# Causal attention: which engine adds up the probabilities of the fourth head in the first half of the queries

## The chip, the cores and the metric

One core of one Trainium2 chip runs the whole program in one launch. The metric is device time in microseconds (us) per execution; lower is better. TensorE is called PE, VectorE DVE, ScalarE ACT, GpSimd POOL; SP issues DMAs.

## What is computed

The program is two sandwich blocks over x of 4 x 1024 x 128. The change is in the first one's attention: causal, 16 heads, keys and values from a latent of 32.

```python
x = x + _layernorm(_L0_attn_ref(_layernorm(x)))
x = x + _layernorm(_L0_ffn_ref(_layernorm(x)))     # a second attention, then a mixture of experts

q_blhd = jnp.einsum('bld,dhk->blhk', x_bld, Wq)
latent_bll = jnp.einsum('bld,dc->blc', x_bld, Wkv_down)
k_blhd = jnp.einsum('blc,chk->blhk', latent_bll, Wk_up)
v_blhd = jnp.einsum('blc,chk->blhk', latent_bll, Wv_up)
attn = jnp.einsum('bqhd,bkhd->bhqk', q_blhd, k_blhd) / jnp.sqrt(HD)
attn = jax.nn.softmax(jnp.where(mask, attn, neg_inf), axis=-1)
y_blhd = jnp.einsum('bhqk,bkhd->bqhd', attn, v_blhd)
return jnp.einsum('bqhd,hdo->bqo', y_blhd, Wout)
```

## The kernel before

`attend` does the causal attention in 16 steps (s0 to s15), one for each batch and group of four heads (GH = 4). Scores are made transposed: keys on the 128 partitions, up to 512 queries along a row. A step has 12 tiles, `TILES`: k=0 to 3 are the first half of the queries (ch 0) against key blocks kt 0 to 3, k=4 to 11 the second half (ch 1) against kt 0 to 7. Tiles on the diagonal (k=1, 2, 3 and k=9, 10, 11) hold 384, 256 and 128 columns.

For each tile PE makes scores (`scores`, L778, with the mask's product L782), ACT takes the exponential into `probs` (L915, four buffers), PE multiplies by the values (`values`, L800, always one tile behind), and the probabilities are added up elementwise over the tiles into `sums`, which later gives the softmax's denominators. That adding is `add_up` (L636; for k=1 a copy of the first 128 columns by a product with ones, L633, comes ahead of it). Each tile but the first of a half has one add for each head: POOL does heads 0 to 2 (`POOL_HEADS` = 3), DVE head 3. DVE does its add for tile k-1 in the middle of its work for tile k (`add_before`).

A half's end is a chain across engines. PE sums the partitions (`sum_up`, L748), DVE copies the result to `den` (L961), PE turns it (`turn_den`, L758), DVE takes the reciprocal (L968), POOL widens it (`spread`, L870, 128x512), PE turns it back (`turn_rec`, L767) and DVE multiplies the output (`divide`, L977). For the half ch 1 of step s-1 the parts are due at tiles k=2 (sum), 3 (den) and 4 (rec) of step s; for ch 0 at k=6, 7 and 8. In POOL's program `spread(s-1, 1)` stands behind the adds of k=3, and it blocks what is behind it until the reciprocal is there.

Beside that, PE makes a second product of the next step's queries and keys in row form, to find each row's maximum: 48 units (`max_unit`, L732), spread over the tiles k=0 to 7. DVE reduces each (L939 on the diagonal, L944 else) from one of four banks, `ps_w`, which units, sums and turned blocks share in order: PE may be four pieces of work ahead of DVE at most (`work_full`, `work_free`). At k=8 the maxima are turned and copied to a row (L957), and SP places them with a DMA (L681) that the next step's first scores wait for (`max_in`). s0's units run ahead of it, and s15 has none, as no step follows.

At the start of s2, s5, s8 and s11 ACT issues a DMA of 6.7 MB that blanks a quarter of the slots (L897). PE works through its instructions in order, so what it waits for at `turn_rec` or a unit holds the scores and values behind it.

```python
mine, done = (POOL_HEADS, pool_added) if j < POOL_HEADS else (GH - POOL_HEADS, dve_added)
wait_from(eng, done, added(s, k, mine) - 2 * mine + j % mine + 1)
```

Of the kernel before, what the change touches and what calls it, by code (L numbers as in the profile page):

```python
# [25 lines left out]
GH = 4  # L26
# [434 lines left out]
def attend(nc, tag, causal, q_hi_d, q_lo_d, k_hi_d, k_lo_d, v_d, y_d, scale, t, c):  # L461
# [13 lines left out]
    NCT = len(TILES)  # L475
# [5 lines left out]
    NP = 4  # L481
    NS = 3 if causal else 4
    DEN_COL = 0 if causal else HD2
    POOL_HEADS = GH - 1

    AT_SUM, AT_DEN, AT_REC = (2, 3, 4) if causal else (None, 1, 3)
    NW = 4 if causal else 3
# [18 lines left out]

        return FIRST_S[k] + max(u for u, (heads, _) in enumerate(UNITS_S[k]) if heads.start <= j < heads.stop) + 1

    ADDED = [sum(kt > 0 for _, kt in TILES[:k + 1]) for k in range(NCT)]

    def added(s, k, heads):

        return heads * (s * ADDED[-1] + (ADDED[k] if k >= 0 else ADDED[k + NCT] - ADDED[-1]))


    room = np.cumsum([0] + [2 * HALF - (max(0, (kt - 4 * ch) * P) if causal else 0) for ch, kt in TILES[:SPAN]])
# [43 lines left out]
    with ExitStack() as ctx:  # L560
# [56 lines left out]
        def add_up(eng, s, k, j):  # L617

            ch, kt = TILES[k]
            if kt == 0:  # L620
                return
            mine, done = (POOL_HEADS, pool_added) if j < POOL_HEADS else (GH - POOL_HEADS, dve_added)
            lo = first_col(ch, kt)
            eng.wait_ge(exp_done, s * NE + head_done(k, j))

            wait_from(eng, done, added(s, k, mine) - 2 * mine + j % mine + 1)
            so_far = sums[:, ch, j, :]
            if kt == 1:

                wait_from(eng, den_ready, (s - 1) * NC + ch + 1)  # L630
                so_far = probs[:, (k - 1) % NP, j, :]
                if lo > 0:
                    eng.tensor_tensor(sums[:, ch, j, 0:lo].rearrange("p (n r) -> p n r", r=R),  # L633
                                      so_far[:, 0:lo].rearrange("p (n r) -> p n r", r=R),
                                      c["ones"][:, :].unsqueeze(1).to_broadcast([P, lo // R, R]), ALU.mult)
            eng.tensor_tensor(sums[:, ch, j, lo:HALF], so_far[:, lo:HALF], probs[:, k % NP, j, lo:HALF],  # L636
                              ALU.add).then_inc(done, 1)
# [83 lines left out]
        def _(pe):  # L721
# [19 lines left out]

            def sum_up(w, bank, s, ch):

                pe.wait_ge(pool_added, added(s, ENDS[ch], POOL_HEADS))
                pe.wait_ge(dve_added, added(s, ENDS[ch], GH - POOL_HEADS))
                wait_from(pe, work_free, w - NW + 1)
                for j in range(GH):
                    last = pe.matmul(ps_w[R * j:R * j + R, bank, :], c["ones"][:, :], sums[:, ch, j, :],  # L748
                                     start=True, stop=True)
                last.then_inc(work_full, 1)  # L750
# [113 lines left out]
        @block.gpsimd  # L864
        def _(pool):
            def spread(s, ch):

                pool.wait_ge(rec_ready, s * NC + ch + 1)
                wait_from(pool, y_ready, s * NC + ch)
                pool.tensor_tensor(wide[:, :, :, :], rec[:, :, :].unsqueeze(3).to_broadcast([P, 4, GH, R]),  # L870
                                   c["ones"][:, :].unsqueeze(1).unsqueeze(1).to_broadcast([P, 4, GH, R]),
                                   ALU.mult).then_inc(wide_ready, 1)

            def step(s, buf, rnd, has_prev, has_next):
                for k in range(NCT):
                    for j in range(POOL_HEADS if causal else 0):
                        add_up(pool, s, k, j)
                    if k == AT_DEN and has_prev:
                        spread(s - 1, 1)
                    if k == ENDS[0] + 1 + AT_DEN:  # L880
                        spread(s, 0)

            for i in range(1, NB):
                fill(pool, i, filled_later)
            run_steps(step)
            spread(GROUPS - 1, 1)

        @block.scalar
        def _(act):
            def take_raw(s, ch):  # L890
                act.wait_ge(pv_done, s * NCT + ENDS[ch] + 1)
                wait_from(act, y_ready, (s - 1) * NC + ch + 1)
                nc.scalar.copy(raw[:, ch, :], ps_o[:, :]).then_inc(raw_ready, 1)

            def blank_slots(part):
                of = t["slots"][part // 2].rearrange("(q n p) w -> q p n w", q=2, p=P)[part % 2]
                act.dma_start(of, c["blank"][:, :].unsqueeze(1).to_broadcast(  # L897
                    [P, BLOCKS * SLOTS // P // 2, ROW])).then_inc(c["blanked"], 16)

            def step(s, buf, rnd, has_prev, has_next):  # L900
                if causal and s % 3 == 2 and s // 3 < 2 * HALVES:
                    blank_slots(s // 3)
                for k in range(NCT):
                    ch, kt = TILES[k]
                    lo = first_col(ch, kt)
                    wait_from(act, pv_done, s * NCT + k - NP + 1)
                    if causal:
                        last = k - NP + (TILES[k - NP][1] == 0)
                        wait_from(act, pool_added, added(s, last, POOL_HEADS))
                        wait_from(act, dve_added, added(s, last, GH - POOL_HEADS))  # L910
                    for u, (heads, cols) in enumerate(UNITS_S[k]):
                        m = s * NE + FIRST_S[k] + u
                        nh = heads.stop - heads.start
                        act.wait_ge(scores_ready, m + 1)
                        nc.scalar.activation(probs[:, k % NP, heads, cols],  # L915
                                             ps_s[:, m % NS, 0:nh * (cols.stop - cols.start)].rearrange(
                                                 "p (j n) -> p j n", j=nh),
                                             ACT.Exp, scale=scale).then_inc(exp_done, 1)
                    if k == 0 and has_prev:
                        take_raw(s - 1, 1)  # L920
                    if k == ENDS[0] + 1:
                        take_raw(s, 0)

            if not causal:
                act.wait_ge(rows_in, 16)
                for i in range(NB):
                    nc.scalar.copy(many[i][ROW_M:ROW_M + GH, :, :],
                                   rows[ROW_M:ROW_M + GH, :].rearrange("r (j n) -> r j n", j=GH)).then_inc(rows_filled, 1)
            run_steps(step)
            take_raw(GROUPS - 1, 1)  # L930

        @block.vector
        def _(dve):
# [46 lines left out]

            def add_before(s, k, has_prev):

                for j in range(POOL_HEADS, GH):
                    if k > 0:
                        add_up(dve, s, k - 1, j)
                    elif has_prev:
                        add_up(dve, s - 1, NCT - 1, j)

            def step(s, buf, rnd, has_prev, has_next):
                uses, _ = plan(has_prev, has_next)  # L990
# [31 lines left out]
            run_steps(step)  # L1022
            s, base = GROUPS - 1, work_base(GROUPS - 1) + plan(True, False)[1]
            if causal:
                for j in range(POOL_HEADS, GH):
                    add_up(dve, s, NCT - 1, j)
                take_sum(base, base % NW, s, 1)
                base += 1
# [1687 lines left out]
```

## Time and profile before

| | |
|---|---|
| median of 3 runs | 2168.88 us (2166.8 to 2172.18) |
| the profiled execution | 2151.62 us, of it span 2149.5 us |
| PE, DVE, ACT, POOL busy over the span | 82%, 72%, 52%, 37% |
| causal attention, all 16 steps | about 174 to 898 us of the span |

The profiled execution is 17 us shorter than the median of the timed runs. Busy shares are means over stages with different limits; the rows below are of the causal attention alone where a window is given. In a timeline row the columns are start in us, duration in us, engine, line, operation, output<-input, count, and in brackets the idle time ahead of it and what ended it. Records of one line that follow each other are merged, and ends overlap the next start a little.

### The profile page before, as it was taken

Reading aid. Unit: us, or ns where it says so; the run is one execution under the profiler, and the core shown is the slowest. Engines: PE = TensorE matmul, PEld = TensorE weight load, DVE = VectorE, ACT = ScalarE, POOL = GpSimd, SP = SyncE. Lnnn points to the kernel's source line nnn. Section 1 sums busy time; section 2 is a strip of 40 time slices with the busy share of each in tenths; the row PEclk is TensorE's granted clock in tenths of the full one; section 3 lists DMA queues with packets and bytes.
Section 4 is the critical chain, followed back from the end, with each engine's and each line's share of the span. In section 5 each row is a group of like instructions: output and inputs, shape, how many; then the busy total and the mean of one; then the engine's idle time right before and its main releaser. Section 6 shows DMA issues by size and latency. Waiting matters only on the chain. (4 is left out here: it accounts for less than half of the span.)

```text
span 2149.5 us, 31729 instructions
## 1 busy us (share of the span) xinstructions
PE 1771.9 (82%) x10318; PEld 924.8 (43%) x10318; DVE 1547.3 (72%) x3333; ACT 1107.1 (52%) x2172; POOL 796.6 (37%) x787
## 2 busy tenths in 40 slices
PE   5748899989899898566389998899989998879891
PEld 3325445544555454254133333333333333359891
DVE  3457888878799797268388887887778777626356
ACT  2213544444445455211057777677767776656465
POOL 0004777768677688401200001030203010315764
PEclk9767999989899899688579999999999999999996
DMA  6661392842926520247510100010001100024562
GB/s 200 229 186 40 87 185 55 152 76 71 201 50 135 98 55 11 78 147 264 182 44 26 35 25 26 25 56 25 26 25 56 36 24 18 29 64 116 144 203 78
DMA packets 143455, 192.64 MB, mean 90 GB/s; under 512 B 17345, under 2 KB 103845, under 8 KB 142912
## 3 DMA queue, kind: packets, MB, share of 16 engines
q1 hardware_dynamic: 85504, 154.77, 25.1%
q10 hardware_dynamic: 52800, 27.42, 7.9%
q0 software_dynamic: 4992, 8.48, 1.1%
q8 instruction: 81, 1.33, 0.3%
q14 instruction: 78, 0.64, 0.1%
HBM read 99.63 MB, written 92.24 MB: 89 GB/s over the span
## 5 line engine op out<-in xcount | busy, mean ns | idle before, releaser
L1339 DVE TENSOR_REDUCE f_part_max<-f_ps_m 128x2 f32<-128x1024 f32 x512 | 602.3, 1219 | 179.1 <-PE f_ps_m L1191 175.2
L1301 ACT ACTIVATE f_probs<-f_ps_s 128x512 f32<-128x512 f32 x1024 | 531.8, 603 | 209.6 <-PE f_ps_s L1220 209.0
L915 ACT ACTIVATE a_probs<-a_ps_s 128x512 f32<-128x512 f32 (+1 forms) x608 | 319.4, 575 | 385.0 <-PE a_ps_s L782 213.3
L636 POOL TENSOR_TENSOR a_sums<-a_sums,a_probs 128x512 f32<-128x512 f32 (+3 forms) x384 | 374.6, 1009 | 9.2 <-ACT a_probs L915 9.1
L1220 PE MATMUL f_ps_s<-f_q,f_k 64*128 64x512 f32 x1024 | 344.9, 479 | 18.3 <-ACT f_probs L1301 14.7
L732 PE MATMUL a_ps_w<-a_one,a_many 96*128 96x512 f32 (+3 forms) x768 | 277.7, 422 | 52.5 <-DMA a_one<-k1h 21.7
L778 PE MATMUL a_ps_s<-a_many,a_one 97*128 97x512 f32 (+1 forms) x608 | 275.8, 476 | 21.5 <-DMA a_many<-a_rows 18.1
L1220 PEld LDWEIGHTS f_ps_s<-f_q,f_k 64*128 64x128 f32 x1024 | 141.6, 189 | 340.1 <-ACT f_probs L1301 247.1
L1233 PE MATMUL f_ps_o<-f_probs,f_v 128*32 128x512 f32 x2048 | 279.6, 619 | 0.0
L939 DVE CUSTOM_DVE_ANT_0 a_masked<-a_ps_w,strip_q 128x384 f32<-128x384 f32 (+3 forms) x512 | 225.4, 485 | 64.8 <-PE a_ps_w L732 64.6
L1191 PE MATMUL f_ps_m<-f_k,f_q 63*128 63x512 f32 x1024 | 191.7, 440 | 54.3 <-DMA f_k<-k2h 29.7
L732 PEld LDWEIGHTS a_ps_w<-a_one,a_many 96*128 96x128 f32 x768 | 168.7, 221 | 105.0 <-DVE a_part_max L944 45.4
L778 PEld LDWEIGHTS a_ps_s<-a_many,a_one 97*128 97x128 f32 x608 | 125.6, 209 | 164.6 <-ACT a_probs L915 67.2
L944 DVE TENSOR_REDUCE a_part_max<-a_ps_w 128x1 f32<-128x512 f32 x256 | 166.0, 684 | 26.9 <-PE a_ps_w L732 21.5
L800 PE MATMUL a_ps_o<-a_probs,a_v 128*32 128x512 f32 (+3 forms) x1536 | 172.8, 523 | 0.2 <-ACT a_probs L915 0.2
L1938 POOL DMA_INDIRECT slots<-r_rows,r_slot x64 | 64.1, 1002 | 238.7 <-DVEq L2099 220.1
L1191 PEld LDWEIGHTS f_ps_m<-f_k,f_q 63*128 63x128 f32 x1024 | 102.3, 196 | 112.7 <-DVE f_part_max L1339 65.0
L2313 POOL DMA_INDIRECT pairs<-e_y_out,e_x_in x92 | 94.8, 1031 | 124.2 <-DVE e_y_out L2437 103.0
L636 POOL TENSOR_TENSOR a_sums<-a_probs 128x384 f32<-128x384 f32 (+1 forms) x96 | 109.4, 1153 | 78.3 <-ACT a_probs L915 78.3
L636 DVE TENSOR_TENSOR a_sums<-a_sums,a_probs 128x512 f32<-128x512 f32 (+3 forms) x128 | 128.6, 1005 | 12.0 <-ACT a_probs L915 4.3
L2637 PE MATMUL e_ps_y<-e_w2s,e_hid 128*128 128x128 f32 x736 | 92.1, 280 | 0.0
L2557 ACT ACTIVATE e_hid<-e_ps_h,e_w2s 128x256 f32<-128x256 f32 x184 | 72.2, 475 | 36.1 <-DMA e_w2s<-in_w2b 25.3
(263 smaller groups left out, 1901.1 us busy)
## 6 DMA issues: line engine op xcount, KB each, us to landing
slots<-blank ACTq DMA_DIRECT2D x4, 6695.0 KB, 47.9
a_many<-q1h SPq DMA_DIRECT2D x32, 512.0 KB, 7.0
e_w2s<-in_w2b SPq DMA_DIRECT2D x46, 258.0 KB, 2.8
q1h<-q_hi SPq DMA_DIRECT2D x16, 512.0 KB, 2.6
q1l<-q_lo SPq DMA_DIRECT2D x16, 512.0 KB, 3.8
a_many<-q1l SPq DMA_DIRECT2D x16, 512.0 KB, 9.1
y<-a_y SPq DMA_DIRECT2D x32, 256.0 KB, 2.0
m_y<-y SPq DMA_DIRECT2D x4, 2048.0 KB, 8.0
```

The costliest lines, as they stand in the source:

```text
L636: eng.tensor_tensor(sums[:, ch, j, lo:HALF], so_far[:, lo:HALF], probs[:, k % NP, j, lo:HALF], ALU.add).then_inc(done, 1)
L732: pe.matmul(ps_w[:, bank, 0:width], q, k, start=True, stop=True).then_inc(work_full, 1)
L778: last = pe.matmul(ps_s[:, m % NS, 0:n], one[buf][0:KROWS, kt * P:(kt + 1) * P], many[buf][0:KROWS, heads, ch * HALF + cols.start:ch * HAL ...
L800: last = pe.matmul(ps_o[R * j:R * j + R, lo:HALF], lhs, probs[:, k % NP, j, lo:HALF], start=kt == 0, stop=k in ENDS)
L915: nc.scalar.activation(probs[:, k % NP, heads, cols], ps_s[:, m % NS, 0:nh * (cols.stop - cols.start)].rearrange("p (j n) -> p j n", j=nh) ...
L939: dve.tensor_tensor_reduce(out=masked[:, bank, 0:width], in0=ps_w[:, bank, 0:width], in1=c["strip_q"][:, HALF - width:HALF], scale=1.0, sc ...
L944: dve.reduce_max(part_max[:, i, j, kk:kk + 1], ps_w[:, bank, 0:width], AX.X).then_inc(work_free, 1)
L1191: last = pe.matmul(ps_m[:, w % NW, jj, :], q[buf][own, pair, at], k[buf][own, pair, kk * HALF:(kk + 1) * HALF], start=True, stop=True)
L1220: pe.matmul(ps_s[:, m % NS, :], k[buf][own, j // 2, kt * P:(kt + 1) * P], q[buf][own, j // 2, ch * HALF:(ch + 1) * HALF], start=True, stop ...
L1233: last = pe.matmul(ps_o[R * j:R * j + R, :], v[buf][:, kt, j * R:(j + 1) * R], probs[:, n % NP, j, :], start=kt == 0, stop=kt == NT - 1)
L1301: nc.scalar.activation(probs[:, n % NP, j, :], ps_s[:, m % NS, :], ACT.Exp, scale=scale).then_inc(exp_done, 1)
L1339: dve.reduce_max(part_max[:, h % 2, i, 2 * pair:2 * pair + 2, kk], ps_m[:, place["max", u] % NW, :, :], AX.X).then_inc(max_taken, 1)
```

## The change

The one constant `POOL_HEADS` becomes a pair, `ON_POOL`: in the first half of the queries (ch 0) POOL adds all four heads, in the second half three as before. DVE has no adds for the tiles k=1, 2, 3 any more; its adds for k=5 to 11 stay. The counts that others wait for are worked out for each engine (`ADDS`). For kt = 1 the wait for the own earlier add is left out, as that add reads no earlier sum.

```diff
-    POOL_HEADS = GH - 1
+    ON_POOL = (GH, GH - 1)
...
+    ADDS = {"pool": np.cumsum([ON_POOL[ch] * (kt > 0) for ch, kt in TILES]).tolist(),
+            "dve": np.cumsum([(GH - ON_POOL[ch]) * (kt > 0) for ch, kt in TILES]).tolist()}
+
+    def added(s, k, on):
+
+        n = ADDS[on]
+        return s * n[-1] + (n[k] if k >= 0 else n[k + NCT] - n[-1])
...
-            mine, done = (POOL_HEADS, pool_added) if j < POOL_HEADS else (GH - POOL_HEADS, dve_added)
+            pool_heads = ON_POOL[ch]
+            on, mine, nth, done = ("pool", pool_heads, j, pool_added) if j < pool_heads \
+                else ("dve", GH - pool_heads, j - pool_heads, dve_added)
...
-            wait_from(eng, done, added(s, k, mine) - 2 * mine + j % mine + 1)
+            if kt > 1:
+                wait_from(eng, done, added(s, k, on) - 2 * mine + nth + 1)
...
-                pe.wait_ge(pool_added, added(s, ENDS[ch], POOL_HEADS))
-                pe.wait_ge(dve_added, added(s, ENDS[ch], GH - POOL_HEADS))
+                pe.wait_ge(pool_added, added(s, ENDS[ch], "pool"))
+                wait_from(pe, dve_added, added(s, ENDS[ch], "dve"))
...
-                    for j in range(POOL_HEADS if causal else 0):
+                    for j in range(ON_POOL[TILES[k][0]] if causal else 0):
                         add_up(pool, s, k, j)
...
-                for j in range(POOL_HEADS, GH):
-                    if k > 0:
-                        add_up(dve, s, k - 1, j)
-                    elif has_prev:
-                        add_up(dve, s - 1, NCT - 1, j)
+                if k == 0 and not has_prev:
+                    return
+                of, at = (s, k - 1) if k > 0 else (s - 1, NCT - 1)
+                for j in range(ON_POOL[TILES[at][0]], GH):
+                    add_up(dve, of, at, j)
```

ACT's waits ahead of reusing a buffer of `probs` change in the same way.

## Rows read from the trace of the kernel before

**Rows 1.** The page's first line.
```profile
span 2149.5 us, 31729 instructions
```
**Rows 2.** Busy time by windows: stretch, sum, then engines with counts, granted clock, DMA.
```profile
180.00:895.00 715.00, 638.93 (x3601) 343.36 (x3600) 588.68 (x1495) 334.49 (x635) 533.67 (x559) 0.91 0.45 90
```
**Rows 3.** Groups by line and shape, 0 to 900 us: busy us, mean ns | idle before.
```profile
L636 POOL TENSOR_TENSOR a_sums<-a_probs 128x384 f32<-128x384 f32 x48 | 48.8, 1016 | 0.0
...
L633 POOL TENSOR_TENSOR a_sums<-a_probs,ones 128x128 f32<-128x128 f32 x48 | 22.3, 465 | 95.9 <-ACT a_probs L915 95.9
...
L636 DVE TENSOR_TENSOR a_sums<-a_probs 128x384 f32<-128x384 f32 x16 | 17.0, 1064 | 0.0
L633 DVE TENSOR_TENSOR a_sums<-a_probs,ones 128x128 f32<-128x128 f32 x16 | 16.6, 1039 | 3.6 <-ACT a_probs L915 3.6
```
**Rows 4.** Who waited for whom, 100 to 850 us: total us, times, longest us.
```profile
PEld a_ps_w L732 <- DVE a_part_max L944: 45.4, 99, 1.5
POOL a_wide L870 <- DVEq L971: 42.1, 29, 2.7
```
**Rows 5.** Timeline of step s4, DVE's adds for the first half.
```profile
360.85 1.13 DVE L633 TENSOR_TENSOR a_sums<-a_probs,ones 128x128 f32<-128x128 f32 x1
361.90 1.08 DVE L636 TENSOR_TENSOR a_sums<-a_probs 128x384 f32<-128x384 f32 x1
...
365.95 0.42 DVE L636 TENSOR_TENSOR a_sums<-a_sums,a_probs 128x256 f32<-128x256 f32 x1
```
**Rows 6.** Timeline of step s4, PE: a unit that waits, and turn_rec.
```profile
363.64 0.33 PE L732 MATMUL a_ps_w<-a_one,a_many 96*128 96x128 f32 x1 [0.56 <-DVE a_part_max L944]
...
370.46 0.63 PE L767 MATMUL a_ps_w<-ident,a_wide 128*128 128x128 f32 x4
```
**Rows 7.** Timeline of step s4, POOL to its k=5 adds, and ACT at k=4.
```profile
357.62 0.45 POOL L633 TENSOR_TENSOR a_sums<-a_probs,ones 128x128 f32<-128x128 f32 x1 [1.65 <-ACT a_probs L915]
...
361.79 3.69 POOL L636 TENSOR_TENSOR a_sums<-a_sums,a_probs 128x256 f32<-128x256 f32 x6
...
367.69 1.05 POOL L870 TENSOR_TENSOR a_wide<-a_rec,ones 128x512 f32<-128x512 f32 x1 [2.22 <-DVEq L971]
...
367.93 1.80 ACT L915 ACTIVATE a_probs<-a_ps_s 128x512 f32<-128x512 f32 x3 [4.37 <-PE a_ps_s L778]
...
372.67 3.77 POOL L636 TENSOR_TENSOR a_sums<-a_probs 128x512 f32<-128x512 f32 x3 [3.93 <-ACT a_probs L915]
```
**Rows 8.** Timeline, first POOL add of s3, s5 and s14, and s14's turn_rec.
```profile
313.94 0.46 POOL L633 TENSOR_TENSOR a_sums<-a_probs,ones 128x128 f32<-128x128 f32 x1 [1.64 <-ACT a_probs L915]
...
399.50 0.46 POOL L633 TENSOR_TENSOR a_sums<-a_probs,ones 128x128 f32<-128x128 f32 x1 [1.65 <-ACT a_probs L915]
...
810.31 0.46 POOL L633 TENSOR_TENSOR a_sums<-a_probs,ones 128x128 f32<-128x128 f32 x1 [1.65 <-ACT a_probs L915]
...
824.68 0.63 PE L767 MATMUL a_ps_w<-ident,a_wide 128*128 128x128 f32 x4
```
**Rows 9.** Busy time by windows in s7: same columns as Rows 2.
```profile
501.00:502.00 1.00, 0.44 (x2) 0.02 (x1) 1.00 (x3) 0.60 (x1) 1.00 (x2) 1.00 0.00 0
...
505.00:506.00 1.00, 1.00 (x11) 0.41 (x9) 0.92 (x4) 0.00 (x0) 0.00 (x0) 0.50 0.00 0
```
**Rows 10.** Blanking DMA: the page's issue row, s5's issue, s6's first scores.
```profile
slots<-blank ACTq DMA_DIRECT2D x4, 6695.0 KB, 47.9
...
392.81 0.41 ACTq L897 DMA_DIRECT2D slots<-blank  x1
...
442.09 0.80 PE L778 MATMUL a_ps_s<-a_many,a_one 97*128 97x512 f32 x1 [5.03 <-DMA a_many<-a_rows]
```
**Rows 11.** Timeline of the last step, s15: POOL's adds and turn_rec.
```profile
852.02 0.46 POOL L633 TENSOR_TENSOR a_sums<-a_probs,ones 128x128 f32<-128x128 f32 x1
...
853.88 1.31 POOL L636 TENSOR_TENSOR a_sums<-a_probs 128x384 f32<-128x384 f32 x1
...
861.25 1.11 PE L767 MATMUL a_ps_w<-ident,a_wide 128*128 128x128 f32 x4 [3.14 <-POOL a_wide L870]
```

More of the change, by code:

```diff
@@ L507, in head_done @@
         return FIRST_S[k] + max(u for u, (heads, _) in enumerate(UNITS_S[k]) if heads.start <= j < heads.stop) + 1
-    ADDED = [sum(kt > 0 for _, kt in TILES[:k + 1]) for k in range(NCT)]
-    def added(s, k, heads):
-        return heads * (s * ADDED[-1] + (ADDED[k] if k >= 0 else ADDED[k + NCT] - ADDED[-1]))
+    ADDS = {"pool": np.cumsum([ON_POOL[ch] * (kt > 0) for ch, kt in TILES]).tolist(),
[3 more added lines that the diff above has]
+        return s * n[-1] + (n[k] if k >= 0 else n[k + NCT] - n[-1])
     room = np.cumsum([0] + [2 * HALF - (max(0, (kt - 4 * ch) * P) if causal else 0) for ch, kt in TILES[:SPAN]])
@@ L908, in step @@
                         last = k - NP + (TILES[k - NP][1] == 0)
-                        wait_from(act, pool_added, added(s, last, POOL_HEADS))
-                        wait_from(act, dve_added, added(s, last, GH - POOL_HEADS))
+                        wait_from(act, pool_added, added(s, last, "pool"))
+                        wait_from(act, dve_added, added(s, last, "dve"))
                     for u, (heads, cols) in enumerate(UNITS_S[k]):
@@ L1024, in _ @@
             if causal:
-                for j in range(POOL_HEADS, GH):
+                for j in range(ON_POOL[1], GH):
                     add_up(dve, s, NCT - 1, j)
```

## Prediction

> **What bounds the kernel now.** I read the page first, to see that the span is 2149.5 us [rows 1], and then the busy time by windows, to see which stretch the change can touch. It is the causal attention: in 715 us of it PE is busy 639, DVE 589 and POOL 534 us, with a granted clock of 0.91 [rows 2]. No engine is full. So I looked at who waits for whom: PE's weight loads for the units wait 45 us for DVE's reductions, and POOL's spread waits 42 us for the reciprocal of DVE [rows 4]. That says that DVE holds PE at the units, and that POOL has idle time just ahead of the spread. To see where in a step this happens I followed one undisturbed step, s4, in the timeline. I count from A, the start of POOL's first add of the step, which is when ACT's probabilities of tile k=1 are there (357.62 in s4) [rows 7]. At A+3.2 DVE starts two instructions for head 3, a copy of 1.13 us and an add of 1.08 us; they hold it for 2.06 us [rows 5]. The unit on PE at 363.64 waits for DVE [rows 6], and the next few do as well: PE has used up its lead of four banks. From there PE moves at DVE's pace until the units of k=3 are through. Right behind this stall the clock often falls: in s7 PE is 0.44 busy in the microsecond from 501, and at 505 the granted clock is 0.50, the lower level (1.2 GHz) [rows 9].
>
> **What is removed.** In each of 16 steps DVE loses the copy and the three adds of head 3 in ch 0. The pair at k=2 costs 1.04 and 1.06 us in the mean [rows 3], 2.06 us from start to next start in s4 [rows 5]. The 256-wide add of 0.42 us [rows 5] gives some 0.35 us of pitch, the 128-wide one less. The pair costs DVE far more than its size: POOL does the same 128-wide copy in 0.465 us and the 384-wide add in 1.016 us at the same time [rows 3]. What gives the time back? Without the pair DVE reaches the reductions behind it 2.06 us earlier, and frees the banks so that PE's unit of 363.64 is no longer held. But PE's unit ahead of that one was not held by DVE in s4: it stands behind the scores of k=3. So DVE catches up there and waits some 0.1 us, and the small adds give about as much again. I take 2.1 us a step for the arrival of PE at the values of k=2 and the scores of k=4. The bounds of this term are 1.6 (DVE catches up with PE earlier) and 2.6 us (all four instructions in full).
>
> **What is added.** POOL gets a fourth head for k=1, 2, 3. Three heads of k=1 take from 357.62 to 361.79, so 1.39 us a head; six adds for k=2 and 3 take 3.69 us, so 1.23 us a head [rows 7]. With four heads the adds end at A + 4 x 1.39 + 4 x 1.23 = A+10.5, where they ended at A+7.9. Next in POOL's queue is the spread of 1.05 us [rows 7]. It started at A+10.07, after 2.22 us of waiting for the reciprocal; now the reciprocal comes 2.1 us earlier, at about A+8, and POOL is what is late. The spread then ends at A+11.55, and PE can turn it at about A+11.6 (in s15, where PE waited for exactly this, it followed at once [rows 11]). Who waits: PE at `turn_rec`, and behind it the values of k=3 and the scores of k=5. The adds of k=5 behind the spread on POOL lose nothing, as they have 3.93 us of idle time ahead of them in s4 [rows 7]. ACT needs POOL's adds of k=1 before it may overwrite a buffer at k=4: they now end at A+5.6, and that exponential, at A+10.3 today [rows 7], is due near A+8.
>
> **What a middle step gains.** Today `turn_rec` stands at A+12.84 in s4 (370.46) [rows 6, 7] and at A+14.37 in s14 [rows 8]. Without POOL it would come 2.1 us earlier; with POOL not before A+11.6. So s4 gains 12.84 - 11.6 = 1.25 us, and s14 the full 2.1. From `turn_rec` on everything moves together: PE's values and scores, and DVE, which waits less than a microsecond at the division instead of being busy. POOL's chain from k=5 hangs on the exponential of k=5, moves with it, and its slack against the next step (1.65 us idle ahead of the next A, 399.50 [rows 8]) stays. I read the same distance in the ten middle steps that no blanking DMA holds. It is 12.84 in s1 and s4, between 13.4 and 13.7 in s3, s9, s10, s12 and s13, 14.2 and 14.4 in s7 and s14, and 16.4 in s6. With the cap at 11.6 and 2.1 at most these give 2 x 1.25, about 9.9 for the five, and 3 x 2.1: 18.7 us together.
>
> **The other six steps.** s0 has no spread of an earlier step, so it gains 2.1. In s5, s8 and s11 PE waits at the end for the placed maxima behind the blanking DMA: issued at 392.81, it takes 47.9 us in the median, and s6's first scores run at 442.09 after 5.03 us of waiting [rows 10]. The length of these three is that of the DMA, so they gain nothing. In s2 its end falls about where the next step starts; I take 1 us, from 0 to 2.1. The last step loses. There are no units, and POOL's adds of k=1 start at 852.02 with no idle time ahead of them; `turn_rec` waits 3.14 us for POOL [rows 11]. The fourth head adds 1.39 + 1.23 = 2.6 us to that chain, and about 0.5 comes back where DVE's adds no longer run beside POOL's (one of 1.31 us here against 1.016 in the mean [rows 3, 11]). So -2.1, from -1.5 to -3.
>
> **The sum.** 18.7 + 2.1 + 1 - 2.1 = 19.7 us less. The profiled execution took 2151.6 us (2149.5 of span and 2.1 around it), so it would take 2131.9. The runs' median is 2168.9, 17.3 us more than that execution; with the same difference I predict 2149 us. The other stages are the same instructions, only earlier. The edits of the wait counts, and the wait left out at kt = 1, I cost at nothing: no row shows an add waiting for an own earlier add, and a semaphore wait that is already met hides behind adds of 0.45 us and more.
>
> **The clock** is the largest open term. s3, where it fell in the stretch behind this stall, lasted 43.68 us from A to A; s4, where it didn't, 41.88 [rows 7, 8]: 1.8 us a step. Part of this is already in the longer distances above. If the shorter stall keeps the clock up, about six steps gain another microsecond each behind `turn_rec`: 6 us more. If the new stop at `turn_rec` (about 1 us of PE idle) brings it down behind that point, the two clean steps lose 1.8 us each and the six lose their microsecond: 9 us less gain. Both ends stay in the range.
>
> **Rival 1: the clock stays high** and PE reaches more of the freed time: 19.7 + 6 to 12 us, 2137 to 2143. For it speaks that the falls come right behind the stall; against it, that POOL's chain caps each step at A+11.6. **Rival 2: PE was the bound.** PE is 639 of 715 us busy [rows 2], and what DVE gives up is only idle time: no gain, and the last step's loss of 2.1 makes 2171. Against it is the held unit at 363.64 [rows 6]; it would need the pace behind the stall to be PE's own. Or the clock eats the rest of a smaller gain; together these leave the time within 6 us.
>
> **Rival 3: POOL's longer chain makes it slower.** Place: the spread ahead of `turn_rec`. It decides from the point where four heads and the spread take more than A+12.84, 1.2 us beyond my count. Such a pace is in the trace: in s15 a 384-wide add took 1.31 us [rows 11]. If POOL ran the four heads of k=1 beside a busy DVE at about 1.3 + 0.7 us a head, the chain would end at 4 x 2.0 + 4.9 + 1.05 = A+13.9: 1.1 us late in the clean steps, some 0.3 in the others and another 2 in s15. That is 1.1 x 2 + 0.3 x 7 + 4, near 8 us, and with a lower clock behind it up to 12: 2177 to 2181. Against it: POOL's own adds keep 0.45 and 1.01 us beside DVE's reductions in s4, and the DVE instructions that read two inputs from SBUF are just what leaves this stretch. The Trainium skill bears on this place (SBUF — State Buffer, on the two separate sides): DVE and GpSimd share a pair of ports as an exclusive lock, taken by a DVE instruction with two SBUF inputs and by GpSimd, and the loser is blocked; Perfetto Trace Analysis (Optimizing Scalar/DVE Operations) adds that offloading between the two might not help. By that rule the moved adds would cost POOL all that DVE saves, and the sum would be the loss of this rival; DVE's stretched copy agrees with the lock, POOL's even pace doesn't show a loser on that side.
>
> **Chances.** The forecast, a gain of 10 to 26 us: 0.62. Rival 1, more than 26: 0.13. Rival 2 and what else stays within 0.3% (6.5 us, about what a measurement of this kernel can tell from no change): 0.13. Gains between 6.5 and 10: 0.05. Rival 3: 0.07. Faster by over 0.3%: 0.80, within: 0.13, slower: 0.07. The range of eight in ten reaches from rival 1's better end to a gain just inside no change: 2135 to 2164.
>
> **What would show it.** In the profile after: no DVE row of L633 or of an add for k=1 to 3; POOL's adds of ch 0 at 4 x 1.39 + 4 x 1.23 us; `spread(s-1, 1)` with no idle ahead of it in place of 2.2 us; a wait of PE for POOL of 0.3 to 1.2 us at `turn_rec` in most middle steps; `turn_rec` at A+11.6; A to A near 40.6 us in a clean step; s5, s8 and s11 as long as before; s15 about 2 us longer. I am wrong if the spread still waits for the reciprocal (then more is gained), if POOL's adds stretch above 1.1 us (then less), or if the step is no shorter though DVE's adds are gone.

## The result and the profile after

The median of four runs is 2136.5 us (2135.5 to 2138.7); before had 2168.1 us beside it. The ratio is 0.9836, 95% interval 0.981 to 0.9862: a gain of 31.6 us, faster by more than the 0.3% that can be told. The forecast was 2149 us, a gain of 20. The measured ratio on the median that I started from, 2168.9, gives 2133, just outside my range of 2135 to 2164.

The profiled execution of after is one of the timed runs, 2136.6 us with 2134.5 of span. Span against span the gain is 15.0 us only: the profiled execution of before was 17 us shorter than its own timed runs. Two things have to be explained: where the 15 us came from, and why the runs show twice as much.

The page of after, its first lines (engine, busy us, share, instructions):

```profile
span 2134.5 us, 31721 instructions
## 1 busy us (share of the span) xinstructions
PE 1754.4 (82%) x10318; PEld 912.2 (43%) x10318; DVE 1511.7 (71%) x3269; ACT 1107.1 (52%) x2172; POOL 828.9 (39%) x851
```

DVE has 64 instructions less and POOL 64 more, as the change says. Busy time by windows in after, the stretch of [rows 2] (sum, PE, weight loads, DVE, ACT, POOL, granted clock):

```profile
180.00:895.00 715.00, 620.56 (x3607) 330.86 (x3606) 557.86 (x1440) 333.96 (x635) 566.58 (x624) 0.92 0.47 93
```

POOL is up from 534 to 567 us, DVE down from 589 to 558, and PE down from 639 to 621 with the same work: PE's matmuls take less time because more of them run at the full clock. The granted clock of the whole stretch rose by 0.01 only, as part of after's low time now lies where PE does nothing: from 294.0 to 302.6 us, the wait at the end of s2, PE is busy 0.24 us at a granted clock of 0.68.

The timeline of step s4 in after, POOL from A (353.06) to the adds of k=5, the counterpart of [rows 7]:

```profile
353.06 0.46 POOL L638 TENSOR_TENSOR a_sums<-a_probs,ones 128x128 f32<-128x128 f32 x1 [1.66 <-ACT a_probs L920]
...
358.62 4.45 POOL L641 TENSOR_TENSOR a_sums<-a_sums,a_probs 128x256 f32<-128x256 f32 x8
363.02 1.05 POOL L875 TENSOR_TENSOR a_wide<-a_rec,ones 128x512 f32<-128x512 f32 x1
366.36 3.77 POOL L641 TENSOR_TENSOR a_sums<-a_probs 128x512 f32<-128x512 f32 x3 [2.29 <-ACT a_probs L920]
```

PE and DVE in the same step:

```profile
359.31 0.71 PE L737 MATMUL a_ps_w<-a_one,a_many 96*128 96x128 f32 x2 [0.50 <-DVE a_part_max L949]
363.07 0.39 PE L737 MATMUL a_ps_w<-a_one,a_many 96*128 96x256 f32 x1 [0.21 <-DVE a_part_max L949]
364.12 0.66 PE L772 MATMUL a_ps_w<-ident,a_wide 128*128 128x128 f32 x4
```

```profile
358.56 0.69 DVE L949 TENSOR_REDUCE a_part_max<-a_ps_w 128x1 f32<-128x512 f32 x1 [0.40 <-PE a_ps_w L737]
...
361.73 1.89 DVE L949 TENSOR_REDUCE a_part_max<-a_ps_w 128x1 f32<-128x512 f32 x3 [0.82 <-PE a_ps_w L737]
```

The spread starts at A+9.96 with no idle time ahead of it, and `turn_rec` stands at A+11.06, where it was at A+12.84 [rows 6, 7]. PE still waits for DVE once at k=3, for 0.50 us, in place of a stop at each of the next units. DVE now waits 0.40 us for the unit behind the scores of k=3, and 0.82 us at k=4. The step lasts 40.13 us (A to A) where a step with the full clock lasted 41.88 (s4 before).

From the starts of POOL's first add in all steps (s0's A to s1's A, and so on), the span's 15.0 us divide like this (a positive difference is a loss):

| part | before | after | difference |
|---|---|---|---|
| eleven steps without blanking (s0, 1, 3, 4, 6, 7, 9, 10, 12 to 14) | 474.8 | 451.2 | -23.6 |
| four with blanking (s2, s5, s8, s11) | 195.8 | 203.4 | +7.6 |
| s15, A to its last `turn_rec` | 45.0 | 46.8 | +1.8 |
| ahead of s0's A | | | +0.6 |
| behind the attention | 1252.5 | 1251.1 | -1.4 |

The steps with a blanking DMA got longer. PE in after, the first scores behind two of these DMAs (those of s2 and s5; all four wait 8.2 to 9.2 us, where [rows 10] had 5.03 and s2 none):

```profile
302.65 0.80 PE L783 MATMUL a_ps_s<-a_many,a_one 97*128 97x512 f32 x1 [8.41 <-DMA a_many<-a_rows]
```

```profile
436.28 0.79 PE L783 MATMUL a_ps_s<-a_many,a_one 97*128 97x512 f32 x1 [9.18 <-DMA a_many<-a_rows]
```

### The profile page after: what moved, and what is told of

It is laid out like the page before. It is cut to its first block and busy times, and to the rows that moved or that the text cites. A ratio compares the mean times of both kernels' runs of the same rounds, so it can differ in the third digit from the quotient of the medians.

```text
span 2134.5 us, 31721 instructions
## 1 busy us (share of the span) xinstructions
PE 1754.4 (82%) x10318; PEld 912.2 (43%) x10318; DVE 1511.7 (71%) x3269; ACT 1107.1 (52%) x2172; POOL 828.9 (39%) x851
## 5 line engine op out<-in xcount | busy, mean ns | idle before, releaser
L641 POOL TENSOR_TENSOR a_sums<-a_sums,a_probs 128x512 f32<-128x512 f32 (+3 forms) x416 | 385.6, 964 | 6.1 <-ACT a_probs L920 5.9
L783 PE MATMUL a_ps_s<-a_many,a_one 97*128 97x512 f32 (+1 forms) x608 | 269.2, 464 | 39.7 <-DMA a_many<-a_rows 37.5
L737 PE MATMUL a_ps_w<-a_one,a_many 96*128 96x512 f32 (+3 forms) x768 | 262.4, 409 | 41.4 <-DMA a_one<-k1h 21.6
L737 PEld LDWEIGHTS a_ps_w<-a_one,a_many 96*128 96x128 f32 x768 | 160.0, 211 | 88.6 <-DVE a_part_max L949 36.8
L641 POOL TENSOR_TENSOR a_sums<-a_probs 128x384 f32<-128x384 f32 (+1 forms) x112 | 125.4, 1131 | 44.4 <-ACT a_probs L920 44.4
L641 DVE TENSOR_TENSOR a_sums<-a_sums,a_probs 128x512 f32<-128x512 f32 (+1 forms) x96 | 114.8, 1196 | 11.4 <-ACT a_probs L920 4.3
L1920 POOL TENSOR_TENSOR r_x<-r_turn,r_x 128x1024 f32<-128x1024 f32 x3 | 7.1, 2374 | 220.4 <-ACT r_turn L1882 220.4
```

Source lines behind the costliest of these rows:

```text
L737: pe.matmul(ps_w[:, bank, 0:width], q, k, start=True, stop=True).then_inc(work_full, 1)
L783: last = pe.matmul(ps_s[:, m % NS, 0:n], one[buf][0:KROWS, kt * P:(kt + 1) * P], many[buf][0:KROWS, heads, ch * HALF + cols.start:ch * HAL ...
```

## The experiments

Each batch ran on one chip and shared its runs of before. Times are medians in us, ratios are to before of the same batch, with the 95% interval.

| run | us | before | ratio |
|---|---|---|---|
| e1_before (one run) | 2151.2 | 2145.2 | |
| e2_both | 2151.9 | 2145.2 | 1.0017 (0.9978 to 1.0056) |
| e3_relief | 2123.2 | 2145.2 | 0.9894 (0.9864 to 0.9925) |
| e4_thirds | 2086.4 | 2145.2 | 0.9735 (0.968 to 0.979) |
| e5_before_thirds | 2130.6 | 2180.0 | 0.9772 (0.9755 to 0.9788) |
| e6_after | 2135.5 | 2180.0 | 0.9799 (0.9782 to 0.9815) |
| e7_early_thirds | 2081.3 | 2180.0 | 0.9542 (0.9522 to 0.9562) |
| e8_thirds | 2089.0 | 2180.0 | 0.9575 (0.9541 to 0.9609) |
| e9_before (one run) | 2153.9 | 2147.3 | |
| e10_both_thirds | 2125.6 | 2147.3 | 0.9901 (0.987 to 0.9931) |
| e11_k1_thirds | 2118.1 | 2147.3 | 0.9873 (0.9811 to 0.9934) |
| e12_k23_thirds | 2132.4 | 2147.3 | 0.9928 (0.9903 to 0.9953) |
| e13_after | 2122.9 | 2143.6 | 0.9899 (0.9854 to 0.9944) |
| e14_one_add | 2158.0 | 2143.6 | 1.0055 (1.0026 to 1.0085) |
| e15_one_reduce | 2086.5 | 2143.6 | 0.9726 (0.9687 to 0.9765) |

### The base: before and after on several chips

> The kernel before, unchanged, once more with a profile, because the profile of before that the prediction was read from lasted 2151.6 us and the timed runs 2167 to 2172. Theory 'state of the profile': a profile near 2167 will show where the other 16 us are, and I expect them in the causal attention, at the end of the four steps with a blanking DMA (waits of the first scores for the placed maxima over 5 us) and in the clock behind them; then the steps without blanking are as long as in the first profile. Rival: the 16 us are spread over the whole program, or in the later stages, and say nothing on this change.

> The kernel after, unchanged, on the chip of this batch, beside before. Theory: with the whole blanking DMAs the time of before wanders by some 25 us from run to run, since each of four steps ends where a DMA lands and the clock is low behind it; after has the same four ends. So the gain of after lies anywhere from 10 to 32 us by the state of the chip, and is smaller here than the 31.6 us of the first timing. Rival: 31.6 us hold on any chip.

> The kernel before, unchanged, once more with a profile. On the three chips so far its timed runs had medians of 2168, 2145 and 2180 us, while its two profiles lasted 2151 us both. Theory: a profile in one of the longer states shows more time at the lower clock in the causal attention (102 and 112 us of it low in the two profiles, between 180 us and its end), and the rest of the program as long as ever (1251 us). Rival: the longer state is in the other stages, 16 us more behind the attention.

> The kernel after beside before once more. Theory: after is 2132 to 2140 us on every chip, since its middle steps are at the full clock, and before is what wanders (2137 to 2182). Beside a before of 2145 us the gain is then 5 to 15 us, and beside one of 2180 it is 44. Rival: both move together and the ratio is 0.98 here as well.

Before, unchanged, has medians of 2168, 2145, 2180, 2147 and 2144 us in the five batches (the first timing among them), and within one batch it ran from 2137 to 2164 (the second). After has 2136.5, 2135.5 and 2122.9. The gain of the same edit is 31.6, 44.5 and 20.7 us. So the size of the gain belongs to the pair of kernel and chip: where before takes 2168 and more it is over 30 us, where it takes 2144 it is 21. I expected a smaller gain in e6 and found a larger one, and in e13 after came out 9 us below the range that I had written. The three profiles of before that I have (2151.6, 2151.2 and 2153.9) all come from the shorter kind of execution, and in all of them the rest of the program behind the attention takes 1250 to 1258 us. What the executions of 2168 to 2182 us do in the 16 to 30 us that are over, no profile shows; e9 met a chip of the shorter kind. That stays open. Two things on record bear on it. The seven executions of 2178 to 2183 us have a mean granted clock of 0.886 to 0.891, those of 2136 to 2164 us one of 0.893 to 0.904, so the long ones spend more time at the lower clock; whether that is the cause or comes behind longer waits is not shown. And with the blanking DMAs cut in thirds (below) the difference is gone: kernels with adds of DVE left in the first half take 2130.6 us in the batch where before takes 2180, and 2125.6 and 2132.4 where it takes 2147. That speaks for the large DMAs as the place, though e5 itself was timed in one batch only.

### Load for POOL without relief for DVE, and relief without load

e2_both and e10_both_thirds leave DVE's adds in place, and POOL adds head 3 of ch 0 into a tile that nobody reads:

```diff
-            on, mine, nth, done = ("pool", pool_heads, j, pool_added) if j < pool_heads \
-                else ("dve", GH - pool_heads, j - pool_heads, dve_added)
+            on, mine, nth, done = ("dve", 1, 0, dve_added) if on_dve else ("pool", pool_heads, j, pool_added)
+            into = spare[:, :] if j == GH - 1 and not on_dve else sums[:, ch, j, :]
```

> The kernel after, but DVE keeps its adds of head 3 in the first half of the queries; POOL's fourth head there goes to a spare tile that nobody reads. So POOL carries the added work and DVE is not relieved. My theory: without relief the reciprocal comes at A+10 as before, POOL's eight more instructions fill the 2.2 us in which it waited for it, and only the last step gets longer: 0 to 5 us slower than before. The theory that the two engines block each other (rival 3 of the prediction): both sets run side by side, the adds of both stretch, and it is 8 us or more slower than before.

The ratio is 1.0017 with 1 in its interval, 0.2% or 4 us where I had 0 to 5: load alone costs nothing that can be told. The interval reaches up to 12 us, so the time alone doesn't rule out rival 3 (8 us or more). Its steps do: at the full clock they last 41.72 us in e2 where before has 41.88, and `turn_rec` comes at A+12.68 where before has A+12.84, so the load delays no middle step. The engines do block each other here, though: POOL's fourth 384-wide add in s4 of e10 takes 1.31 us, the three ahead of it 1.00 to 1.03. In the last step of e2 `turn_rec` waits 4.21 us, where it waited 3.14.

e3_relief leaves head 3 out of the denominators of ch 0 (its sums there are a constant 1), so that DVE is relieved and POOL is not loaded:

```diff
-    ON_POOL = (GH, GH - 1)
+    ON_POOL = (GH - 1, GH - 1)
...
-                for j in range(ON_POOL[TILES[at][0]], GH):
-                    add_up(dve, of, at, j)
+                if TILES[at][0] == 1:
+                    add_up(dve, of, at, GH - 1)
```

> Head 3 is left out of the denominators in the first half of the queries altogether (its sums there are a constant 1), so DVE is relieved and POOL does three heads as before. My theory: the spread waits for DVE's reciprocal again, for a short time, turn_rec moves from A+11.05 to about A+10.5, and the last step loses nothing: 5 to 8 us less than the kernel after, about 2130 us beside 2136.5. The theory that POOL's chain doesn't matter for the gain: the same as after within 2 us. The theory that DVE's relief is not what the gain comes from: near before.

POOL's spread in s4 of e3_relief (A = 352.64), and PE's `turn_rec`:

```profile
360.62 1.05 POOL L875 TENSOR_TENSOR a_wide<-a_rec,ones 128x512 f32<-128x512 f32 x1 [0.47 <-DVEq L976]
```

```profile
363.67 0.63 PE L772 MATMUL a_ps_w<-ident,a_wide 128*128 128x128 f32 x4
```

The widened block is there at A+9.03, and still PE turns it at A+11.03, where after has A+11.06. So A+11.03 is where PE arrives by itself, and POOL's chain, which ends at A+11.01 in after, holds it by 0.03 us at most. My expectation of 5 to 8 us missed. The ratio of e3 is 0.9894, that of e13_after 0.9899, but the two are from different batches, and after had 0.9836 and 0.9799 in others; the steps at the full clock decide it, 40.07 us in e3 and 40.13 in after. The whole gain of a middle step is DVE's relief, and the fourth head on POOL is free but for s15.

### The blanking DMAs out of the way

e4_thirds and e8_thirds are after with these DMAs cut in thirds, one in each of s1 to s12; e5_before_thirds has the same edit on before:

```diff
-                if causal and s % 3 == 2 and s // 3 < 2 * HALVES:
-                    blank_slots(s // 3)
+                if causal and 1 <= s <= 6 * HALVES:
+                    blank_slots(s - 1)
```

> The kernel after with the blanking DMAs cut in thirds, one in each of the steps s1 to s12 in place of four whole ones in s2, s5, s8 and s11. In the profile after the first scores behind each whole one wait 8.2 to 9.2 us, and the granted clock is low for 17 us around. Theory: this wait swallows what these four steps gained, so cutting it gives 4 x 8.5 us of waiting and some 2 us of clock each back: 30 to 42 us less than after, 2095 to 2107 us. Rival: the DMAs' bytes are the limit, not their place; the thirds hold the maxima of each step a little and it is within 6 us of after.

> e4_thirds once more, to stand beside e5_before_thirds and e7_early_thirds on one chip: 2081 to 2090 us, all steps near 40.13 us.

> The kernel before with the blanking DMAs cut in thirds, as in e4_thirds, so that no step ends at a large DMA. Beside e8_thirds on the same chip it gives the change alone. Theory 'DVE's relief': every step but the last gains 12.84 - 11.05 = 1.8 us where the clock is high in both, and the falls of the clock behind the stall at k=3 (43.7 against 41.9 us a step) stay with this kernel alone. With 15 steps at 41.9 to 43.7 us against 40.13, less 2 us for the last step, it is 25 to 50 us slower than e8_thirds, that is 2110 to 2135 us. Rival 'the clock doesn't depend on the stall': its steps fall to the lower clock as rarely as those of e8_thirds do, and it is 24 us slower, no more. Rival 'the gain comes through the blanking DMAs': the difference is under 10 us.

The waits for the placed maxima are gone, and e4 is 59 us faster than before and some 36 to 50 us faster than after (2086.4 against 2122.9 to 2136.5, in other batches); on one chip it is 46.5 us (e8 against e6). With the DMAs in thirds the edit under study is worth 2130.6 - 2089.0 = 41.6 us on one chip. Windows of the attention up to the last step, e8_thirds and then e5_before_thirds (granted clock third from the end):

```profile
180.00:795.00 615.00, 574.41 (x3470) 306.95 (x3468) 544.20 (x1419) 316.76 (x606) 535.87 (x592) 0.99 0.49 104
```

```profile
180.00:840.00 660.00, 606.14 (x3462) 328.70 (x3460) 586.29 (x1492) 318.04 (x607) 501.63 (x528) 0.94 0.45 98
```

The same matmuls take 574 us in the one and 606 in the other. Most steps of e8 last 40.1 us; those of e5 last 41.9 where the clock is high and 42.8 to 46.4 where it falls. From s0's A to s15's they take 608.0 and 653.3 us. Of these 45.3 us, 15 x 1.75 = 26 are the shorter step at the full clock. The other 19 are nearly all the clock: it is low for 82 us of this stretch in e5 and for 14 us in e8. In s15 the first `turn_rec` gives 1.8 back.

Four steps of e8 last 42.2 to 42.8 us (s3, s6, s10 and s11). In each of them DVE's add for k=5, its first in the second half, takes 3.59 us, where its median is 1.09:

```profile
L641 DVE TENSOR_TENSOR a_sums<-a_probs x16: 870/1090/3586, 197.5 to 805.2; 128x512 f32<-128x512 f32 x16
```

```profile
317.81 3.59 DVE L641 TENSOR_TENSOR a_sums<-a_probs 128x512 f32<-128x512 f32 x1
```

In s3 (A = 300.06) PE then stands 1.5 us ahead of a unit at A+22.0, and the clock falls at A+24.2. e5 has such an add of over 3.4 us in three steps (s7, s10, s12), and in s7, where the clock stays high behind it, the step lasts 43.5 us instead of 41.9. So the adds that DVE keeps are at times held behind POOL too, in e8 as in e5.

### Does the stall bring the clock down?

e10_both_thirds is e8_thirds with DVE's four instructions in ch 0 put back, while POOL's work stays that of e8.

> e2_both (DVE keeps its adds, POOL's fourth head goes to a spare tile) with the blanking DMAs in thirds. It puts DVE's stall at k=3 back, and nothing else, as POOL's work is that of e8_thirds. Theory 'the stall brings the clock down': the lower clock is back in the middle steps, 60 us or more of it where e8_thirds had 0 to 14, and the time is that of e5_before_thirds within 5 us, 35 to 50 us over e8_thirds. Rival 'only the relief of 1.8 us a step counts': 25 to 30 us over e8_thirds, with the clock as high as there.

e10_both_thirds, windows up to the last step:

```profile
180.00:823.00 643.00, 593.16 (x3430) 320.50 (x3432) 583.35 (x1477) 314.38 (x601) 537.73 (x583) 0.95 0.44 99
```

It takes 2125.6 us, 37 to 39 us over e4 and e8, and the granted clock is 0.95 in place of 0.99. Its steps at the full clock last 41.7 us, 1.6 more than 40.13; the others up to 45.7. Both parts of the loss come back with DVE's instructions alone. The comparison with e4 and e8 goes across batches; with the ratios (0.9901 against 0.9735 and 0.9575) the sign is beyond doubt, the size less so. The places agree: 11 of the 13 falls of the clock in the steps of e5 begin between A+7.4 and A+9.8, right behind the stall at k=3, and the other two behind the held adds of s10 and s12. In e10 it is 10 of 13 from A+7.9 to A+9.7, and the other three stand behind held adds of k=5. In e8 all four stand behind such an add, and none at A+7 to A+10.

### Only a part of the adds moved, and the spread moved ahead

e11_k1_thirds moves the pair of k=1 only, e12_k23_thirds the two small adds only. `ON_POOL` is a count for each tile there, and an add waits for the one before it of its head, on whichever engine that was:

```diff
+    ON_POOL = [GH if (ch, kt) == (0, 1) else GH - 1 for ch, kt in TILES]      # e11
+    ON_POOL = [GH if (ch, kt) in ((0, 2), (0, 3)) else GH - 1 for ch, kt in TILES]      # e12
...
-                wait_from(eng, done, added(s, k, on) - 2 * mine + nth + 1)
+                wait_from(eng, *nth_add(k - 1))
```

> e8_thirds, but POOL takes over head 3 for k=1 only (the copy and the 384-wide add, the pair that held DVE for 2.06 us); the 256-wide and the 128-wide add of k=2 and 3 stay on DVE. Theory 'it is the pair': turn_rec at A+11.4 to 11.6, the clock stays up, 40.5 us a step: 5 to 9 us over e8_thirds, and the last step a little shorter. Rival 'all four count alike, or the small ones bring the clock down too': 20 us or more over e8_thirds.

> The counterpart of e11_k1_thirds: POOL takes head 3 for k=2 and 3 only, the pair of k=1 stays on DVE. Theory 'it is the pair': the stall remains, turn_rec at A+12.3 to 12.5, the clock still falls: within 10 us of e5_before_thirds, 30 us or more over e8_thirds. Rival: half of the gain, 20 us over e8_thirds.

e12 is at 2132.4, where e5 is at 2130.6, on another chip; within their profiles the steps at the full clock are 41.87 us in both. The small adds alone bring nothing, as expected. But e11 didn't bring the rest. At 2118.1 it is about 30 us over e4 and e8 where I had 5 to 9, with `turn_rec` at A+12.87 and 41.9 us a step. DVE in s5 of e11 (A = 392.86), and POOL beside it:

```profile
399.17 0.29 DVE L950 CUSTOM_DVE_ANT_0 a_masked<-a_ps_w,strip_q 128x128 f32<-128x128 f32 x1
399.38 2.65 DVE L644 TENSOR_TENSOR a_sums<-a_sums,a_probs 128x256 f32<-128x256 f32 x1
401.95 0.28 DVE L950 CUSTOM_DVE_ANT_0 a_masked<-a_ps_w,strip_q 128x128 f32<-128x128 f32 x1
```

```profile
397.42 1.03 POOL L644 TENSOR_TENSOR a_sums<-a_probs 128x384 f32<-128x384 f32 x1
398.39 3.36 POOL L644 TENSOR_TENSOR a_sums<-a_sums,a_probs 128x256 f32<-128x256 f32 x6
```

The 256-wide add took 0.42 us in [rows 5], where POOL had just ended its run at 365.5. In e11 the add starts at A+6.5 instead of A+8.3, as the pair ahead of it is gone, and POOL's run is one head longer and ends at A+8.9. So the add falls into the run, and ends 0.3 us behind it.

> e8_thirds with POOL's spread of the earlier step put ahead of its adds of k=3 instead of behind them. In the profile of e3_relief turn_rec came at A+11.04 with no load on POOL, in e4_thirds at A+11.06 with four heads. Theory 'POOL's chain just fits': the middle steps stay at 40.1 us and only the last gains 1 to 2 us where PE waits 4.2 us for the spread: 1 to 3 us faster than e8_thirds. Theory of the prediction (POOL caps each step): 0.5 us or more a step, 8 us or more.

```diff
+                    if k == AT_DEN and has_prev:
+                        spread(s - 1, 1)
                     for j in range(ON_POOL[TILES[k][0]] if causal else 0):
                         add_up(pool, s, k, j)
-                    if k == AT_DEN and has_prev:
-                        spread(s - 1, 1)
```

The spread starts 1.65 us earlier, at A+8.28, and `turn_rec` stays at A+11.04, the step at 40.07 us: once more POOL was not what held the step. In s15 `turn_rec` comes at A+9.35 in place of A+10.99. The median of 2081.3 (2077.1 to 2085.6) is the best of all, 7.7 under e8 (2080.3 to 2096.3); the runs overlap, and e4, the same kernel as e8, had 2086.4. The profile of e7 has one held add in its middle steps (s2), that of e8 four, so most of the 7.7 is not the edit.

### One useless instruction on DVE

e14_one_add and e15_one_reduce are e8_thirds with one instruction more on DVE in the middle of k=3, on tiles of its own:

```diff
                             add_before(s, k, has_prev)
+                            if k == 3:
+                                dve.tensor_tensor(spare[:, 0, :], spare[:, 1, :], spare[:, 2, :], ALU.add)      # e14
+                                dve.reduce_max(spare[:, 0, 0:1], spare[:, 1, :], AX.X)      # e15
```

> e8_thirds with one useless DVE add of 128x256 from two spare tiles into a third, in the middle of the work of k=3, where POOL runs its adds of k=1 to 3 without a gap. It waits for no other engine. Theory 'held until POOL's run ends': the add takes 2 to 4 us where 0.42 is its time alone, turn_rec moves to A+12.9 or later, the steps last 42 us or more: 25 us or more over e8_thirds (2080 to 2090). Rival 'priced at its own length': 0.35 us a step, 5 us over e8_thirds.

> The same place, but a DVE reduction of 128x256 with one SBUF input in place of the add. Theory 'two SBUF inputs are what collides with POOL': it takes its own 0.3 to 0.4 us, the steps are 40.5 us, 3 to 8 us over e8_thirds. Rival 'anything on DVE that reads SBUF is held there': as slow as e14_one_add.

The source line of the instruction in e14 and in e15 (duration in ns: least, median, most):

```profile
L1007 DVE TENSOR_TENSOR a_spare<-a_spare x16: 522/3730/3741, 192.6 to 857.9; 128x256 f32<-128x256 f32 x16
```

```profile
L1007 DVE TENSOR_REDUCE a_spare<-a_spare x16: 414/415/421, 187.6 to 788.2; 128x1 f32<-128x256 f32 x16
```

The timeline of s4 in e14 (A = 364.35), POOL, DVE, PE:

```profile
369.90 4.42 POOL L642 TENSOR_TENSOR a_sums<-a_sums,a_probs 128x256 f32<-128x256 f32 x8
375.93 1.05 POOL L876 TENSOR_TENSOR a_wide<-a_rec,ones 128x512 f32<-128x512 f32 x1 [1.61 <-DVEq L980]
```

```profile
370.87 3.73 DVE L1007 TENSOR_TENSOR a_spare<-a_spare 128x256 f32<-128x256 f32 x1
374.53 0.28 DVE L948 CUSTOM_DVE_ANT_0 a_masked<-a_ps_w,strip_q 128x128 f32<-128x128 f32 x1
```

```profile
374.87 1.22 PE L738 MATMUL a_ps_w<-a_one,a_many 96*128 96x512 f32 x2 [2.13 <-DVE a_part_max L948]
```

The add shares no data with POOL and waits for no engine, and yet it ends only at 374.60, 0.3 us after POOL's eight adds are over (369.90 + 4.42 = 374.32). The steps go from 40.1 to about 44.2 us and the kernel to 2158.0, 72 us over e15. The reduction, with one SBUF input, takes its 0.415 us, costs nothing that can be told (2086.5), and even its own length is hidden. The two differ in the operation and in what they write as well as in their inputs. But the masking L948, which reads one tile of PSUM and one of SBUF and writes 128 columns, keeps its 0.28 us beside POOL's adds (0.28 and 0.29 us in e11 too), so writing to SBUF beside POOL is not what costs. What collides with POOL is a DVE instruction with two inputs in SBUF.

By the Trainium skill (SBUF — State Buffer, on the two separate sides) such an instruction contends with a GpSimd instruction that reads SBUF for a shared pair of ports, an exclusive lock that is held for the whole instruction while the other fully blocks. These runs agree that DVE is blocked, but it was blocked for longer than one instruction: the add of e14 took 3.73 us, until a run of eight adds of GpSimd was over.

## Why the prediction was right or wrong

**What bounds the kernel: right.** DVE held PE at the units of k=3, and DVE's two-input instructions beside POOL were the reason. e3 has the full gain of a middle step with nothing added anywhere.

**The relief, "2.1 us a step": too large.** It is 12.84 - 11.05 = 1.8 us. DVE catches up with PE twice, by 0.40 us at k=3 and by 0.3 us more than before at k=4; I had counted 0.1.

**The cap, "A+11.6": failed in its reading.** POOL's chain ends at A+11.0, not 11.55: the eight adds of k=2 and 3 take 4.45 us, not 4 x 1.23 = 4.9. DVE's pair, which ran into POOL's 256-wide adds before, is gone. And it is no cap: PE arrives at A+11.03 to 11.04 with POOL free (e3, e7). Two errors against each other left 1.25 us for a clean step; it was 1.75. The waits of PE of 0.3 to 1.2 us at `turn_rec` that I wanted to see in most steps are not there.

**The clock, counted at nothing: the term that failed.** I had seen that the clock falls right behind the stall, priced it at 1.8 us a step, put its better end at 6 us and left it out of the sum. In e5 against e8 it is 19 us. With the stall gone the clock stays up nearly throughout (0.94 to 0.99), and with DVE's instructions put back it falls again (e10). With the whole DMAs little of this shows: of the 23.6 us of the eleven steps below, 11 x 1.75 = 19.3 are the shorter step, which leaves 4 for the clock and all else. This was rival 1, at 0.13. The time of 2136.5 lies beside its 2137 to 2143, but in the first pair of profiles the clock did not give the 6 to 12 us that it had asked for; the time came by the base (below), and that is luck for rival 1.

**The steps with blanking: half right.** s5, s8 and s11 gained nothing, as said. For s2 I had taken 1 us of gain, and it lost 5.7: it reached its end early enough to be held by the DMA, and the clock fell in the 8.4 us of waiting (at 297.2) and stayed low until 314.2, 3 us into the next step. In the first profile the eleven steps without blanking gave 23.6 us, where I had 18.7 + 2.1 = 20.8, and the four with it took 7.6 back.

**The last step, "-2.1": right**, with +1.8 us, in the place and by the wait that I named (4.20 us for the spread, where [rows 11] had 3.14).

**The base, "with the same difference": the step that put the time out of reach.** The sum was 19.7 us and the spans gave 15.0, so the sum by itself promised too much, not too little. 19.7 us less than a profiled execution of 2151.6 is 2132; that profile came to 2136.6, 15.0 less, and the runs to 2136.5. The 17.3 us that I carried over from before are not there in after. The runs gave 31.6, 44.5 and 20.7 because before is 2168, 2180 or 2144 while after stays within 2123 to 2137. One profile of before, 17 us under its own runs, was a warning that I noted and carried along as a constant. It should have widened the range on the side of a larger gain.

**Rivals 2 and 3** did not come. PE was not the bound: with the held unit released the step at the full clock is 1.75 us shorter with the same matmuls. The load on POOL alone costs 0.2%, not told from nothing, and delays no middle step (e2). What I had worked out from the lock, that the moved adds cost POOL all that DVE saves, did not come. The change wins because what DVE keeps in this stretch has at most one input in SBUF, and what it gave up was all that it read from there with two. In the second half DVE keeps such adds, and there it is still held in some steps: in after s10 lasts 43.2 us (40.1 in e6 and e13) and s14 41.1 (38.4 there), each with a k=5 add of 3.58 us or more.

## What to carry to other kernels

An elementwise instruction of two SBUF inputs on DVE beside a busy GpSimd can cost not its length but what GpSimd has left to do. Look for all of them in such a stretch before moving some: with the pair moved and the small adds left, most of the gain was missing (e11), and one such add put in cost 72 us (e14). Price a stall of TensorE with the clock behind it, by the length of steps with and without a fall, and put that into the sum. Compare the profiled execution with the timed runs before building on it: a gap between them is not a constant that the changed kernel must keep (17.3 us in before, none in after). When every period but some gets shorter, look at what those some wait for: here a large DMA in four steps took back a third of the gain, and cutting it in thirds was worth more than the edit under study.

## What the runs showed of the hardware that I had not expected

A DVE add of 128x256 that takes 0.42 us alone takes 2.65 us (e11) and 3.73 us (e14) beside GpSimd: it is held not for one instruction of GpSimd but for a run of adds without a gap. It is not a matter of narrow adds only. In the second half of the queries most of DVE's 512-wide adds take 1.1 to 1.6 us beside GpSimd's, but that of k=5 took 3.59 us in four steps of e8. In s4 it started at A+17.75 and took its turn after one add of GpSimd, whose next add then lasted 1.73 us in place of 1.28; in s3 it started at the same A+17.75, and GpSimd's next two adds went ahead of it. What decides whether DVE gets its turn is not shown.

The reverse is small: GpSimd's 384-wide add went from 1.0 to 1.31 us where DVE's adds ran beside it, a 512-wide one from 1.28 to 1.73.

Before varied from 2136 to 2183 us over the batches, 2%, with the same instructions; e4 and e8, one kernel with the cut DMAs in two batches, stayed within 2080 to 2096, and their profiles, 2079 and 2089 us of span, differ mostly in the four held adds of e8 and the falls of the clock behind them: the way from s0's A to s15's is 600.3 us in e4, where the middle steps have none, and 608.0 in e8.
